# Attention edges with weights in PSUM and one summing reduction, and a gate stage written out by blocks

## The edit

In `attend`, the softmax weights `wgt` move from SBUF to PSUM (written there by ScalarE, read by VectorE). The four weighted values and the decayed accumulator are no longer added pairwise in the ring and the accumulator: they are written side by side into a buffer `terms` of five rows, and one `tensor_reduce` sums them into the accumulator. The ring buffer's semaphore is raised when the weighted values are written. In `gate_nodes` the loops over blocks become straight-line code with two buffers per tile (three for the result, with a semaphore each), sigmoid becomes a tanh of half its argument, and the two operations over all blocks become one per block.

```diff
-        wgt = ph.sb("wgt", [P, 2, ROWS, heads])
+        terms = ph.sb("terms", [P, ROWS, D])
+        psW = [ph.ps(f"psW{i}", [P, 512]) for i in range(2)]
+        wgt = [ps[:, 0:ROWS * heads].rearrange("p (r h) -> p r h", h=heads) for ps in psW]
-        CH = 12 * AQ
+        CH = 10 * AQ
...
+                def weigh(w, at):
+                    vals = ring[at][:, :, D:D2].rearrange("p s (h d) -> p s h d", h=heads)
+                    return dve.tensor_tensor(terms[:, 0:QE, :].rearrange("p s (h d) -> p s h d", h=heads), vals,
+                                             bc(w[:, 0:QE, :], 3, [P, QE, heads, hd]), ALU.mult)
+                def decay(w, acc):
+                    return dve.tensor_tensor(terms[:, QE, :].rearrange("p (h d) -> p h d", h=heads), acc.rearrange("p (h d) -> p h d", h=heads),
+                                             bc(w[:, QE, :], 2, [P, heads, hd]), ALU.mult)
+                def add_up(acc):
+                    return dve.tensor_reduce(acc, terms[:, :, :].rearrange("p r d -> p d r"), AX.X, ALU.add)
...
-                        weighted = step.put(dve.tensor_tensor(vals, vals, bc(w[:, 0:QE, :], 3, [P, QE, heads, hd]), ALU.mult))
+                        weighted = step.put(weigh(w, at))
+                        decayed = step.put(decay(w, acc))
                         dve.wait_ge(s_xr, t * AQ + (k + 3))
                         scored = step.put(dve.tensor_reduce(score[:, 0:QE, :].rearrange("p s h -> p (s h)"),
                                                             prod[:, :, :].rearrange("p s (h d) -> p (s h) d", d=hd), AX.X, ALU.add))
+                        step.until(weighted)
+                        dve.nop().then_inc(s_done[at], 1)
                         b_next = block_of(k + 1, t) if k < AQ - 1 else None
                         step.put(dve.tensor_reduce(tot[:, :], w[:, 0:QE, :].rearrange("p r h -> p h r"), AX.X, ALU.add))
-                        step.until(weighted)
-                        halved = step.put(dve.tensor_tensor(v[:, 0:2, :], v[:, 0:2, :], v[:, 2:4, :], ALU.add))
+                        step.until(decayed)
                         step.until(scored)
                         masked = step.put(dve.tensor_tensor(score[:, 0:QE, :], score[:, 0:QE, :], bc(mask, 2, [P, QE, heads]), ALU.add))
-                        step.put(dve.tensor_tensor(acc_h, acc_h, bc(w[:, QE, :], 2, [P, heads, hd]), ALU.mult))
+                        step.put(add_up(acc))
                         step.until(masked)
                         dve.nop(nofuse=True)
                         highest = step.put(dve.tensor_reduce(m, score.rearrange("p r h -> p h r"), AX.X, ALU.max))
-                        step.until(halved)
-                        summed = step.put(dve.tensor_tensor(v[:, 0, :], v[:, 0, :], v[:, 1, :], ALU.add))
                         step.until(highest)
                         dve.tensor_tensor(score, score, bc(m, 1, [P, ROWS, heads]), ALU.subtract).then_inc(s_cat, 1)
-                        step.put(dve.tensor_tensor(l, l, tot[:, :], ALU.add))
-                        step.until(summed)
-                        step(dve.tensor_tensor(acc, acc, v[:, 0, :], ALU.add))
-                        dve.nop().then_inc(s_done[at], 1)
+                        step(dve.tensor_tensor(l, l, tot[:, :], ALU.add))
...
 # gate_nodes, ScalarE
-                    act.activation(gi[:, :], psA[:, 0:D], ACT.Sigmoid)
-                    act.activation(gc[:, :], psA[:, D:D2], ACT.Tanh)
-                    act.activation(go[:, :], psB[:, 0:D], ACT.Sigmoid).then_inc(s_g, 1)
+                    act.activation(io[:, b % 2, :], psA[b % 2][:, :], ACT.Tanh, scale=0.5)
+                    act.activation(gc[:, b % 2, :], psB[b % 2][:, 0:D], ACT.Tanh).then_inc(s_g, 1)
...
+                for i in range(NB + 2):
+                    if i + 2 < NB:
+                        stage(i + 2)
+                    if i + 1 < NB:
+                        turned(i + 1)
+                    if 1 <= i < NB + 1:
+                        gates(i - 1)
+                    if i >= 2:
+                        squash(i - 2)
...
 # gate_nodes, VectorE
-                step(dve.tensor_tensor(acc, acc, bc(rl[:, :], 2, [P, NB, D]), ALU.mult))
-                step(dve.tensor_tensor(acc, acc, bc(bias[:, :], 1, [P, NB, D]), ALU.add))
+                def mix(b):
+                    acc = S["big"][:, b, D:D2]
+                    dve.scalar_tensor_tensor(acc, acc, rl[:, b:b + 1], bias[:, :], ALU.mult, ALU.add).then_inc(s_n, 1)
```

More of the change, by code:

```diff
@@ L1657, in _ @@
                         act.wait_ge(s_cat, t * AQ + (k + 1))
-                        act.activation(wgt[:, k % 2, :, :], cat[:, k % 2, :, :], ACT.Exp).then_inc(s_exp, 1)
+                        act.activation(wgt[k % 2], cat[:, k % 2, :, :], ACT.Exp).then_inc(s_exp, 1)
             @block.tensor
@@ L1698, in block_of @@
                     return dve.value_load(rec[0:1, k, BLOCK:BLOCK + 1], min_val=0, max_val=NB - 1)
+                def weigh(w, at):
[7 more added lines that the diff above has]
+                    return dve.tensor_reduce(acc, terms[:, :, :].rearrange("p r d -> p d r"), AX.X, ALU.add)
                 def last_values(step, t, k, at, b):
                     dve.wait_ge(s_exp, t * AQ + (k + 1))
-                    w = wgt[:, at % 2, :, :]
-                    v = ring[at][:, :, D:D2]
+                    w = wgt[at % 2]
                     acc = blk(S["big"], b)[:, D:D2]
-                    acc_h = acc.rearrange("p (h d) -> p h d", h=heads)
                     l = blk(S["l"], b)[:, 0:heads]
-                    vals = v.rearrange("p s (h d) -> p s h d", h=heads)
                     dve.nop(nofuse=True)
                     dve.tensor_tensor(l, l, w[:, QE, :], ALU.mult)
-                    dve.tensor_tensor(vals, vals, bc(w[:, 0:QE, :], 3, [P, QE, heads, hd]), ALU.mult)
+                    step.put(weigh(w, at))
+                    step.put(decay(w, acc))
                     step(dve.tensor_reduce(tot[:, :], w[:, 0:QE, :].rearrange("p r h -> p h r"), AX.X, ALU.add))
-                    step(dve.tensor_tensor(v[:, 0:2, :], v[:, 0:2, :], v[:, 2:4, :], ALU.add))
-                    dve.tensor_tensor(acc_h, acc_h, bc(w[:, QE, :], 2, [P, heads, hd]), ALU.mult)
                     dve.tensor_tensor(l, l, tot[:, :], ALU.add)
-                    step(dve.tensor_tensor(v[:, 0, :], v[:, 0, :], v[:, 1, :], ALU.add))
-                    step(dve.tensor_tensor(acc, acc, v[:, 0, :], ALU.add))
+                    dve.nop(nofuse=True)
+                    step(add_up(acc))
                     dve.nop().then_inc(s_done[at], 1)
@@ L1725, in _ @@
                 pre(dve.memset(ring[RING - 1][:, :, D:D2], 0.0))
-                pre(dve.memset(wgt[:, 1, 0:QE, :], 0.0))
-                pre(dve.memset(wgt[:, 1, QE, :], 1.0))
+                pre(dve.memset(wgt[1][:, 0:QE, :], 0.0))
+                pre(dve.memset(wgt[1][:, QE, :], 1.0))
                 if layer == 1:
@@ L1743, in _ @@
                         score, m = cat[:, k % 2, :, :], blk(S["m"], b)[:, 0:heads]
-                        w, v = wgt[:, at % 2, :, :], ring[at][:, :, D:D2]
+                        w = wgt[at % 2]
                         acc, l = blk(S["big"], b_prev)[:, D:D2], blk(S["l"], b_prev)[:, 0:heads]
-                        acc_h, vals = acc.rearrange("p (h d) -> p h d", h=heads), v.rearrange("p s (h d) -> p s h d", h=heads)
                         dve.wait_ge(s_x, t * AQ + (k + 1))
@@ L2105, in gate_nodes @@
     L = "L3_gnn_"
-    GATES = (0, 2, 3)
+    GATES = (0, 3, 2)
     with ExitStack() as ctx:
@@ L2112, in gate_nodes @@
         rl = ph.sb("rl", [P, NB])
[L2113 to L2120, removed]
+        hb = ph.sb("hb", [P, 2, D])
+        hbT = ph.sb("hbT", [P, 2, 2, P])
+        io = ph.sb("io", [P, 2, D2])
+        gc = ph.sb("gc", [P, 2, D])
+        cell = ph.sb("cell", [P, 2, D])
+        RES = 3
+        res = ph.sb("res", [P, RES, D])
+        psT, psA, psB = ([ph.ps(f"{n}{i}", [P, 512]) for i in range(2)] for n in ("psT", "psA", "psB"))
+        psW = (psA[0], psA[1], psB[0])
+        s_w, s_v, s_wT, s_wc, s_n, s_st, s_T, s_hT, s_A, s_g, s_c, s_t, s_res = (ph.sem(n) for n in (
             "weights_loaded", "dve_step", "w_turned", "w_copied", "normalised", "staged", "turned",
-            "turned_copied", "gate_sums", "gates_ready", "cell_ready", "cell_tanh", "result_ready", "rows_stored"))
-        IN_LOOP = 3
+            "turned_copied", "gate_sums", "gates_ready", "cell_ready", "cell_tanh", "result_ready"))
+        s_out = [ph.sem(f"rows_stored{k}") for k in range(RES)]
         with nc.Block() as block:
@@ L2132, in _ @@
             def _(pool):
[L2133 to L2137, removed]
+                for b in range(NB):
+                    pool.wait_ge(s_res, b + 1)
+                    pool.indirect_dma_start(out=out[:, :], out_offset=bass.IndirectOffsetOnAxis(ap=S["lane_i"][:, b, 0:1], axis=0),
```

(86 more changed lines are left out.)

## The computation

```python
# layers 1 (4 heads) and 2 (8 heads): per edge a score, then a softmax-weighted sum of values
mod_k = K[src] + 0.2 * rel[:, None, :]            # layer 2: k[src] + edge_attr @ We
scores = jnp.einsum('ehd,ehd->eh', Q[dst], mod_k) / D ** 0.5
...
agg = jax.ops.segment_sum(w[:, :, None] * V[src], dst, num_segments=N)
# layer 3: the gates after the aggregation, h0 = 0, so that the gate f is not needed
hb = jnp.tanh(agg + bias)
gates = hb @ W_ih.T + h0 @ W_hh.T
i, f, g, o = jnp.split(gates, 4, axis=-1)
c1 = jax.nn.sigmoid(i) * jnp.tanh(g)
h1 = jax.nn.sigmoid(o) * jnp.tanh(c1)
```

## The kernel as it stood

| | |
|---|---|
| time, median of 3 runs | 4638.7 us (4635.35 to 4648.51) |
| the profiled execution: its own time / its span | 4651.46 us / 4649.7 us |
| busy: PE / DVE / ACT / POOL | 59% / 70% / 16% / 70% |
| mean granted TensorE clock | 0.776 of full speed |
| attend, layer 1: from the first to the last gather of rows (L1612) | 1845.5 to 2638.9 us |
| attend, layer 2: the same | 2907.5 to 3752.2 us |
| DVE idle before L1748, first operation of a quad, 240 times | 242.1 us, of which 151.7 us for TensorE's keys |
| one gather of rows (L1612) on POOL: shortest, median and mean | 0.94, 0.95 to 1.02, 1.09 to 1.16 us |
| gate_nodes: weights requested to end of the span | 4494.75 to 4649.7 us |
| its two operations over all 25 blocks (L2224, L2225) | 6.83 us each |
| its activation table loads (L2157) | 23, 1.28 us each |

### One profiled run, no edit

How to read it: one execution, slowest core, us unless ns; L and a number is a source line. 1 busy time by engine, 2 the same in 40 slices (tenths; PEclk the granted TensorE clock), 3 DMA queues, 4 the chain that set the end, 5 groups by cost and what they waited for, 6 DMA issues and landing times. The chain is left out here.

```text
span 4649.7 us, 53302 instructions
## 1 busy us (share of the span) xinstructions
PE 2749.6 (59%) x11454; PEld 1452.8 (31%) x11454; DVE 3257.5 (70%) x7577; ACT 752.7 (16%) x2170; POOL 3235.9 (70%) x2929
## 2 busy tenths in 40 slices
PE   4235778877775996666666575887778741000006
PEld 4235322222222884222222243444444320000003
DVE  7497368888885333888888864788888885656552
ACT  0010100000000332233323221111111111000006
POOL 0586767777775776777777576777777736777742
PEclk8555899999997998787778787778887865555559
DMA  3234356666654333655556532665666624444430
GB/s 151 45 97 153 86 143 169 167 170 168 169 168 127 60 60 73 161 161 161 160 161 169 137 76 63 169 170 167 169 169 168 166 69 96 105 105 105 105 68 26
DMA packets 408926, 594.48 MB, mean 128 GB/s; under 512 B 267146, under 2 KB 273430, under 8 KB 407806
## 3 DMA queue, kind: packets, MB, share of 16 engines
q0 software_dynamic: 185552, 519.27, 40.6%
q1 hardware_dynamic: 223278, 74.01, 6.8%
HBM read 532.97 MB, written 59.26 MB: 127 GB/s over the span
## 5 line engine op out<-in xcount | busy, mean ns | idle before, releaser
L1105 POOL DMA_INDIRECT edge_ring<-tab,edge_rec x480 | 531.0, 1106 | 146.3 <-issue 139.2
L1687 PE MATMUL edge_psX<-state,ident 128*128 128x512 f32 x720 | 480.0, 803 | 193.4 <-DMA state<-tab,edge_feat 118.5
L2012 POOL DMA_INDIRECT state<-tab,edge_rec x480 | 472.4, 984 | 154.8 <-issue 145.9
L1682 PE MATMUL edge_psX<-edge_w_edge,edge_featT 64*128 64x256 f32 x1920 | 444.5, 452 | 129.6 <-DVE edge_prod L1749 126.7
L1612 POOL DMA_INDIRECT state<-tab,edge_rec x360 | 418.1, 1161 | 129.8 <-issue 108.5
L1612 POOL DMA_INDIRECT state<-tab,edge_feat x360 | 390.8, 1085 | 109.7 <-issue 100.5
L1682 PEld LDWEIGHTS edge_psX<-edge_w_edge,edge_featT 64*128 64x128 f32 x1920 | 300.2, 219 | 419.8 <-issue 354.9
L1134 PE MATMUL edge_psX<-state,ident 128*128 x720 | 386.6, 648 | 13.2 <-DVE edge_ring L1162 12.4
L2185 PE MATMUL gate_psW<-ident,gate_w_nat 128*128 128x128 f32 x12 | 2.8, 426 | 649.7 <-DMA gate_w_nat<-in_L_gnn_W_ih 649.7
L1162 DVE TENSOR_TENSOR edge_ring<-edge_psX,edge_ring 128x1024 f32<-128x1024 f32 x240 | 293.9, 1224 | 93.9 <-PE edge_psX L1141 54.7
L1167 DVE SCALAR_TENSOR_TENSOR state<-edge_ring,state 128x512 f32 x480 | 333.0, 694 | 30.8 <-DVE edge_ring L1162 18.5
(11 more groups left out here) (444 smaller groups left out, 6273.6 us busy)
## 6 DMA issues: line engine op xcount, KB each, us to landing
sorted_d<-state SPq DMA_DIRECT2D x7, 2380.0 KB
state<-src_rows SPq DMA_DIRECT2D x25, 562.5 KB
state<-low_rows SPq DMA_DIRECT2D x25, 562.5 KB
state<-tab,edge_rec POOLq DMA_INDIRECT x840, 3.6
edge_ring<-tab,edge_rec POOLq DMA_INDIRECT x600, 3.7
update_row_out<-in_edge_attr SPq DMA_DIRECT2D x40, 156.2 KB
edge_rec<-rec_d SPq DMA_DIRECT2D x364, 8.0 KB, 2.9
state<-tab,edge_feat POOLq DMA_INDIRECT x360
```

The lines of the kernel that those rows point to most:

```text
L1105: pool.indirect_dma_start(out=ring[:, k, s, :], out_offset=None, in_=S["tab0"][:, :], in_offset=bass.IndirectOffsetOnAxis(ap=rec[:, k, R_S ...
L1682: pe.matmul(psX[k % 2][:, s % 2, s // 2, :], featT[lo:lo + ED, k % 4, s // PAIR, :], w_edge[lo:lo + ED, :], start=(s < 2), stop=False, ski ...
L1687: last = pe.matmul(psX[k % 2][:, a, :, :], S["ident"][:, :], ring[k % RING].rearrange("p (c a) f -> p a c f", a=2)[:, a, :, 0:D], start=Fa ...
L2012: pool.indirect_dma_start(out=ring[:, k, s, :], out_offset=None, in_=S["tab3"][:, :], in_offset=bass.IndirectOffsetOnAxis(ap=rec[:, k, R_S ...
```

## Forecast, written ahead of the run

VectorE and GpSimd were taken to share the limit in the attend loops, and engines waiting on each other to hold the gate. 4638.7 − 36 (layer 1) − 65 (layer 2) − 49 (gate) gave about 4490 us, range 4420 to 4570.

## On the chip

The edit cost 0.92% of the run time.

The changed kernel takes 4677.4 us (median of 10 runs, 4673.48 to 4697.34) against 4636.87 us before (10 runs): ratio 1.0092, 95% interval 1.0076 to 1.0108. It is slower by 0.9%, with an interval clear of 1, where about 3% faster was forecast, and lies above the forecast range.

What follows compares the result with a forecast made beforehand.

Steps and rivals of the forecast that it cites:

- one reduction of 1,280 elements comes: Attend, VectorE: one reduction replaces three additions (0.68, 0.41, 0.42 us) at about 1.5 us; VectorE then needs 6.25 to 6.35 us per quad.
- the short strided reductions show no sign of it: Attend, VectorE: existing short strided reductions were taken as showing no half-speed reading of terms lying apart.
- The path to a slower kernel: Attend: half-speed reading of terms 1 KB apart gives VectorE 7.8 us per quad, +235 us, kernel near 4780; slower's chance 0.05.
- GpSimd's part: Attend: gathers fall from a mean of 1.09 to 1.16 us to near 0.97; five per layer 2 quad take 6.35 us.
- The gate stage: gate_nodes, 156 us: double buffered and held by TensorE, 87 us plus 20 us of filling and draining, −49 us.
- The rest of the sum: Layer 1 from 6.6 to 6.3 us per quad, −36 us; layer 2 from 7.04 to 6.5, −65 us; gate −49 us.

## Looking back

### Why the prediction was wrong

The main cause of the measured time is the one summing reduction. It reads terms that lie 1 KB apart and takes 2.33 us where about 1.5 was forecast, and VectorE, which sets the pace of both attend layers after the change, pays it once per quad, 240 times: 0.83 us too much each time, about 199 us in all, where the forecast missed by 187. With the reduction alone replaced by three additions the kernel took 4461 us, 216 us less than the changed one (4677 us) and 4% less than before (ratio 0.9605, 0.9572 to 0.9638).

- **The step that failed: "one reduction of 1,280 elements comes, by the reduction of 1,024 in 1.213 us about 1.5 us".** That size was taken from a reduction whose elements lie side by side. The new one measured 2.33 us. With the five terms of a sum placed side by side the same reduction took 1.48 us; with sums four times as long and terms 256 bytes apart it took 2.31 us. So it is the distance, not the number of sums. The two attend layers were forecast shorter by 36 and 65 us and came out longer by 69.6 and 32.8 us: VectorE's round of one quad became 7.0 us in layer 1 and 7.1 in layer 2, not 6.25 to 6.35.

- **The warning was in the trace of the kernel before and was misread: "the short strided reductions show no sign of it".** These are its groups in layer 2 (VectorE, 2900 to 3760 us: busy us, mean ns of one, idle before):

```profile
L1749 DVE TENSOR_TENSOR edge_prod<-edge_psX,state 128x1024 f32<-128x1024 f32 x119 | 145.8, 1225 | 0.0
...
L1753 DVE TENSOR_TENSOR state<-state,edge_wgt 128x1024 f32<-128x1024 f32 x90 | 109.9, 1221 | 0.0
...
L1763 DVE TENSOR_TENSOR state<-state,edge_wgt 128x256 f32 x119 | 49.1, 413 | 0.0
...
L1766 DVE TENSOR_REDUCE m<-edge_cat 128x40 f32 x119 | 25.1, 211 | 0.0
...
L1770 DVE TENSOR_TENSOR edge_cat<-edge_cat,m 128x40 f32<-128x40 f32 x119 | 22.4, 188 | 0.0
```

Elementwise operations of 1,024 and 256 elements take 1225 and 413 ns, that is 1.06 ns per element and, as an estimate, about 142 ns fixed. The maximum over 40 elements, read 32 bytes apart, took 211 ns: less the fixed part, 69 ns, or 1.7 ns per element. The new reduction less its fixed part is (2326 − 142)/1280 = 1.71 ns per element. The small operation had about the same rate, hidden under its fixed cost. The subtraction that follows it reads the same 40 elements side by side and took 188 ns: the 23 ns between the two, 0.58 ns per element, are nearly the 0.65 that the new reduction pays.

- **The path to a slower kernel was named: "if the reduction reads its terms, 1 KB apart, at half speed ... the kernel ends near 4780 us".** The mechanism was this one, but an element took 1.6 times as long, not twice. The sum was also added up wrongly: its own terms, 4638.7 + 235 − 49, give about 4825 us. With the measured 0.83 us more per quad in place of 1.5, the same terms give an estimate of about 4665 us, near the 4677 measured. This path was given a chance of 0.05 on the strength of the misread rows.

- **GpSimd's part was right.** Gathers were to fall to about 0.97 us when the large VectorE operations read only one source from SBUF. Their mean fell from 1.08 to 1.16 us to 0.945 to 0.950, the longest of the 960 to 0.99 us. These are the gathers of layer 2 before, in the changed kernel and with the three additions put back (shortest, median and longest in ns, first and last start in us):

```profile
L1612 POOL DMA_INDIRECT state<-tab,edge_feat x360: 942/947/1995, 2907.5 to 3737.8; - x180
...
L1614 POOL DMA_INDIRECT state<-tab,edge_feat x360: 942/946/959, 2976.7 to 3823.7; - x180
...
L1614 POOL DMA_INDIRECT state<-tab,edge_feat x360: 942/946/1473, 2860.7 to 3617.0; - x180
```

In the changed kernel this could earn little: GpSimd waited for ring buffers that VectorE had not released. With the three additions put back it did earn: layer 2 took 791 us against 864 before. GpSimd sets the pace there, for its five gathers with 0.30 us after each come to 7.0 us per quad before and 6.4 us with the additions, and VectorE's mean round was 7.07 and 6.46 us.
- **The gate stage was right in kind and short in size:** forecast −49 us, measured −59.2 us, since TensorE with hardly any idle time needed 83.9 us for the 25 blocks where 87 were reckoned, and all the rest of the stage cost 12 us where 20 were reckoned. The double buffers, the 23 table loads of 1.28 us that went, and the operations per block came together; what each gave was not separated.

- **The rest of the sum came out near, in part by luck.** With the additions, whose 1.54 us are close to the 1.5 forecast for the reduction, layer 1 was 47.4 us shorter than before, layer 2 72.5 and the gate 56.8; the forecast had 36, 65 and 49. But the forecast set a single round of VectorE (6.3 us) against the average of all quads before (6.6 us in layer 1). In the average there is also a round of about 9 us in the changed kernel once per turn of eight quads: its mean round in layer 1 was 7.30 us, its median 7.01. With the additions the median was 5.94 us and the mean 6.33, so that a round shorter than forecast made up for the term left out. The one mis-sized term, 0.83 us per quad, is enough to turn the forecast gain of 3% into the measured loss of 1%.

What was not tried: the change to weights in PSUM by itself, so that its share in the shorter gathers is argued and not shown, and a layout in which neither the products write nor the reduction reads apart.

### What to carry to other kernels

When operations are merged into one, price the new one by a row with the same distance between its elements, not only with the same count; if only small operations have that distance, subtract the fixed part first and compare the rate per element. Turning the buffer round moved the cost from the reader to the writer here: the reduction fell from 2.33 to 1.48 us, and the two products rose by 1.0 us together. And a change that frees one of two engines that share a limit earns little if it loads the other: add up the round of both, and compare an average with an average.

### What the runs showed of the hardware

All rates leave out the 142 ns that are estimated above as the fixed part of an operation.

- VectorE reading float32 elements far apart: 1.71 ns per element at 1 KB, and (2310 − 142)/1280 = 1.69 ns at 256 bytes, against (1479 − 142)/1280 = 1.04 ns side by side. The Trainium skill, page "SBUF — State Buffer", section "Door 1: The DMA port swizzle", has a note that fits: consecutive accesses to one 16-byte line run at full rate, and each that crosses to a new line pays. The runs here agree in kind; the size of the payment, about two thirds of an element's time, is theirs.
- Writing apart costs about as much as reading apart: with 20 bytes between the results the product of 1,024 elements took 2005 ns against 1215, that is (2005 − 142)/1024 = 1.82 ns per element.
- A reduction into 256 sums of five side by side costs no more per element than an elementwise operation: 1479 ns for 1,280 elements, or 1.04 ns each against 1.06.
- A VectorE operation with one source in PSUM and one in SBUF takes as long as with two in SBUF (1215 against 1221 ns for 1,024 elements). In the kernel whose large operations all have at most one SBUF source, no gather took more than 0.99 us; before, the longest took 2.0 us.
